# Two accumulators for the later stages of a graph network, and another order of the work around them

## The chip, the cores and the metric

The kernel runs on one core of a Trainium2 chip. The core's engines have queues of their own: PE multiplies matrices, DVE (VectorE), ACT (ScalarE) and POOL (GpSimd) work element by element, and SP only starts DMAs. They meet through semaphores. Each engine has a sequencer that reads its queue, does the register work and hands the instructions to the engine; the profile writes its operations as DVEq, PEq and so on. The metric is the time of one execution on the device in microseconds.

## The reference

Two graph layers with residuals over 3125 nodes with 32 features and 53125 edges, sorted by destination. The first makes a weight matrix for every edge; the second is a two-layer mean aggregation (SAGE):

```python
h = jnp.maximum(_layernorm(x, axis=-1), 0.0)
x = x + _L0_gnn_ref(h, edge_index, edge_attr_4, edge_attr_32, ...)   # edge MLP -> products -> segment_sum
                                                                     # + SI_SCALE * (h @ si)
h = jnp.maximum(_layernorm(x, axis=-1), 0.0)
x = x + _L1_gnn_ref(h, edge_index, ...)
# _L1_gnn_ref: h1 = relu(mean_agg(h) @ W1_l + b1 + h @ W1_r)
#              out = mean_agg(h1) @ W2_l + b2 + h1 @ W2_r
# mean_agg(v) = segment_sum(v[src], dst) / max(degree, 1)
```

## The kernel before

**Prologue.** DMAs bring the inputs; DVE normalizes x to h and works out, for each group of edges, where its destinations begin. PE transposes h, ACT copies the result to h_t and lays out the weights W2 and their bias (`w2_ready`). DVE splits the bias into three bfloat16 parts (L1017 and L1020), which SP's DMAs put into `bias_rows` (L433). PE then multiplies h_t with the small matrix `si` (L766, 25 matmuls), DVE adds the result to x, and the main loop begins.

**Main loop (ph 0).** The 425 tiles of 125 edges form 85 groups of 5. POOL gathers the source rows, PE makes the edges' weights (L776, L790, L792), DVE multiplies and sums them to messages (L1085 to L1106), PE adds them up per window of destinations (L819) and DVE adds the window to `acc` (L1054). On the side, the loop keeps for the first 75 groups a table of counts, `adjacency`, as bytes: source column by destination.

**Later stages (ph 1 and 2).** Each phase is one mean aggregation. h is split into three bfloat16 `parts`. The 75 kept groups form 15 units of 5. For each unit, the adjacency bytes are widened to bfloat16 in five pieces, four by ACT (L685) and piece 2 by DVE (`widen`, L1191). PE multiplies all pieces with the parts (`apply`, L865, 25 matmuls) into one of three PSUM banks. DVE then loads the unit's places into registers (L1201) and adds the result to `acc` in 15 pieces, three for each group (`add_window`, L1227), at columns that stand in those registers. Units 0 to 2 and 12 to 14 are written out, units 3 to 11 are a loop. The ten groups that are not kept form a batch, gathered by POOL and summed by PE (L881), and added in two halves of 15 pieces (`batch`), between units 11 and 12. The additions may touch the same columns of `acc`, so each waits for the one before it:

```python
if before is not None:
    dve.wait_ge(sem_of[ph - 1], before + m)
elif m:
    dve.wait_ge(sem_of[ph - 1], m)
to = acc[0:rows, bass.ds(at, w)]
```

**Between the phases.** After the main loop, PE transposes `acc` (L750), DVE adds to x and normalizes again. After phase 1, DVE multiplies `acc` with the inverse degree in seven chunks (L1319), PE makes h1 (L897) and from it y (L901: both halves of sage2, padded to 128 columns), DVE copies y's left half to h (L1328), adds its right half to x (L1331), and splits h into parts. After phase 2, PE transposes `acc` once more and DVE writes the output.

What sets the order is the text: each engine runs its own instructions in the order in which they are written, and the waits do the rest.

Of the kernel before, what the change touches and what calls it, by code (L numbers as in the profile page):

```python
# [27 lines left out]
TILE = 125  # L28
# [17 lines left out]
NQ = len(QS)  # L46
# [12 lines left out]
BANKS = 3  # L59
BEFORE = 12  # L60
BATCH = GROUPS - KEPT
BATCH_TILES = BATCH * GROUP
# [33 lines left out]
def gnn(nc, x_in, src_in, dst_tiles_in, dst_groups_in, ef_t_in, sh_in, w1_in, b1_in, w2_in, si0_in, si1_in,  # L96
        sage1_in, sage1_b_in, sage2_in, sage2_b_in, const_in, columns_in, out):
    ctx = ExitStack()
    with ctx:
# [3 lines left out]
        def sem(name):  # L103
            return ctx.enter_context(nc.semaphore(name))
# [104 lines left out]
        batch_hot = sb("batch_hot", [TILE, BATCH, GROUP, MOST_W])  # L209
        inv_deg = sb("inv_deg", [ROWS, NODES])  # L210
        h1_t = sb("h1_t", [HID1, NODES])
        xc = sb("xc", [TILE, BLOCKS, FEAT])
# [96 lines left out]
        batch_added = [sem(f"batch_added{ph}") for ph in (1, 2)]  # L309
        moved = [sem(f"moved{ph}") for ph in (1, 2)]  # L310
        ef_in = [sem(f"ef_in{s}") for s in range(2)]
        hid_summed = sem("hid_summed")
# [147 lines left out]
        def _(pool):  # L460
# [47 lines left out]
            for ph in (1, 2):  # L508
                if ph == 1:
                    gps.memset(batch_src[:, :], 0).then_inc(cleared, 1)  # L510
                    pool.wait_ge(sums_turned[0], BLOCKS // TURNED)
                else:
                    pool.wait_ge(sage1_summed, -(-NODES // CHUNK))
                gps.memset(acc[0:ROWS, :], 0.0).then_inc(cleared, 1)  # L514

                def gather_batch(v, nb, ph=ph):

                    pool.wait_ge(batch_src_ready[ph - 1], nb)
                    pool.wait_ge(batch_free[ph - 1], nb)
                    pool.wait_ge(table_in[ph], 16)  # L520
                    pool.nop(nofuse=True)
                    for t in range(BATCH_TILES):
                        pool.indirect_dma_start(  # L523
                            out=batch_rows[:, t // GROUP, t % GROUP, :], out_offset=None, in_=tables[ph],
                            in_offset=bass.IndirectOffsetOnAxis(ap=batch_src[:, t:t + 1], axis=0),
                        ).then_inc(batch_in[ph - 1][t // (2 * GROUP)], 16)

                over_batches(pool, n_pass, gather_batch)

        @block.scalar  # L530
        def _(act):
# [147 lines left out]
            for ph in (1, 2):  # L679
# [32 lines left out]
                if ph == 1:  # L712
# [7 lines left out]
                    last.then_inc(h1_ready, 1)  # L720
                    act.wait_ge(y_ready, 1)
                    act.dma_start(tables[2].rearrange("(p b) f -> p b f", b=BLOCKS), h[:, :, :]
# [5 lines left out]
        def _(pe):  # L728
# [30 lines left out]
            pe.wait_ge(filled, 1)  # L759
            pe.wait_ge(w2_ready, 1)  # L760
            pe.wait_ge(bias_in, 2 * PARTS * 16)
            pe.wait_ge(h_t_ready[0], 1)
            pe.wait_ge(spread_read, 1)
            pe.wait_ge(si_scaled, 1)
            for b in range(BLOCKS):
                last = nc.tensor.matmul(psum[:TILE, SI_BANKS[b // 16], (b % 16) * FEAT:(b % 16 + 1) * FEAT],  # L766
                                        of_block(h_t, b), si[:, :], start=True, stop=True)
            last.then_inc(si_summed, 1)
            for ph in range(3):
                def hidden(group):  # L770
# [81 lines left out]
                else:  # L852
# [18 lines left out]
                    def sum_batch(v, nb, ph=ph):  # L871

                        pe.wait_ge(batch_hot_ready[ph - 1], nb)
                        for g in range(BATCH):
                            if g % 2 == 0:
# [15 lines left out]
                    if ph == 1:  # L891
# [8 lines left out]
                        for b in range(BLOCKS):  # L900
                            last = nc.tensor.matmul(psum[:TILE, b // 4, (b % 4) * 128:(b % 4 + 1) * 128],  # L901
                                                    of_block(h1_t, b), sage2[:, :], start=True, stop=True)
                            if b % 4 == 3 or b == BLOCKS - 1:
                                last.then_inc(y_summed, 1)
                        pe.wait_ge(y_left, 1)
                    else:
                        pe.wait_ge(late_added[1], (UNITS - BEFORE) * ADDS)
                        turn_sums(1)

        @block.vector  # L910
        def _(dve):
# [65 lines left out]
            vec.tensor_copy(numbers[:, :], number_f)  # L977
            vec.tensor_copy(more_passes[:, :], span_f[:, :]).then_inc(span_ready, 1)
            dve.wait_ge(graph_in, GRAPH_IN)
            vec.tensor_copy(src_f[:, :], src_all.bitcast(I32))  # L980
# [22 lines left out]
            done(last)  # L1003
            dve.wait_ge(par_in, PAR_IN)
            vec.tensor_scalar(si[:, :], si[:, :], float(SI_SCALE), None, ALU.mult).then_inc(si_scaled, 1)
            dve.wait_ge(filled, 1)
# [7 lines left out]
            done(vec.tensor_copy(steps_row[:, :], steps_f[:, :]))  # L1014
            dve.wait_ge(w2_ready, 1)
            for k in range(PARTS):
                vec.tensor_copy(bias_parts[:, k, :], bias_left[:, :]).then_inc(bias_split, 1)  # L1017
                dve.wait_ge(bias_split, 2 * k + 1)
                if k + 1 < PARTS:
                    vec.tensor_tensor(bias_left[:, :], bias_left[:, :], bias_parts[:, k, :],  # L1020
                                      ALU.subtract).then_inc(bias_split, 1)
                    dve.wait_ge(bias_split, 2 * k + 2)
            dve.wait_ge(si_summed, 1)
# [105 lines left out]
            def messages(group):  # L1129
# [13 lines left out]
                edge_hots(group(0), 2)  # L1143

            for ph in range(3):
                if ph == 0:
# [11 lines left out]
                    over_groups(dve, n_pass, lead, messages, end, place_windows)  # L1158

                    for k in range(BLOCKS // TURNED):  # L1160
                        a, z = k * TURNED, (k + 1) * TURNED
# [12 lines left out]
                    dve.wait_ge(h_ready[1], 1)  # L1174
                else:
                    top, mid, lowest = (parts[:, :, k * FEAT:(k + 1) * FEAT] for k in range(PARTS))
                    if ph == 2:
                        dve.wait_ge(y_ready, 1)
                    for p in range(PIECES):
                        a, z = p * PIECE, (p + 1) * PIECE  # L1180
                        done(vec.tensor_copy(top[:, a:z, :], h[:, a:z, :]))
                        done(vec.tensor_tensor(xc[:, a:z, :], h[:, a:z, :], top[:, a:z, :], ALU.subtract))
# [4 lines left out]
                    def widen(u, again, ph=ph):  # L1187

                        if again:
                            dve.wait_ge(applied[ph - 1], u * PIECES + (3 - PIECES))  # L1190
                        vec.tensor_copy(piece[2][:, :, :], adjacency[:, bass.ds(u * UNIT, UNIT), 2 * PIECE * CW:  # L1191
                                                                      3 * PIECE * CW]).then_inc(dve_pieces[ph - 1], 1)

# [36 lines left out]
                    dve.wait_ge(counts_kept, n_pass * (KEPT * NQ))  # L1230
                    widen(0, False)
                    vec.tensor_copy(rel[:, :, :], rel0[:, :, :])
# [79 lines left out]
                    over_units(dve, unit, middle)  # L1312
                    dve.wait_ge(late_added[ph - 1], (UNITS - BEFORE) * ADDS)
                    if ph == 1:
                        dve.wait_ge(inv_deg_in, 16)

                        for a in range(0, NODES, CHUNK):
                            z = min(a + CHUNK, NODES)
                            vec.tensor_tensor(acc[0:ROWS, a:z], acc[0:ROWS, a:z], inv_deg[:, a:z],  # L1319
                                              ALU.mult).then_inc(mean_ready, 1)  # L1320
# [3 lines left out]
                        y = [(a, z, psum[:TILE, a // 4, 0:(z - a) * 128].rearrange("p (b f) -> p b f", f=128))  # L1324
                             for a, z in ((a, min(a + 4, BLOCKS)) for a in range(0, BLOCKS, 4))]
                        for k, (a, z, got) in enumerate(y):
                            dve.wait_ge(y_summed, k + 1)
                            last = vec.tensor_copy(h[:, a:z, :], got[:, :, 0:FEAT])  # L1328
                        last.then_inc(y_ready, 1)
                        for a, z, got in y:  # L1330
                            last = vec.tensor_tensor(x[:, a:z, :], x[:, a:z, :], got[:, :, FEAT:2 * FEAT], ALU.add)  # L1331
                        last.then_inc(y_left, 1)
                    else:
# [47 lines left out]
```

## Time and profile before

| | us |
|---|---|
| median of 3 runs | 1057.4 (1056.68 to 1057.84) |
| the profiled execution, its own time | 1054.73 |
| its span | 1053.0 |
| PE, DVE, ACT, POOL busy | 651.4, 755.4, 588.1, 541.3 |

The span divides into a prologue of about 51 us, the main loop to 618.6 us, phase 1 to 825.5 us, the step to phase 2 up to 860 us, phase 2 to 1038.9 us and the output. Shares of busy time are an average over these stages: DVE is busy 72% of the span, nearly always in the main loop and under half of the time in phases 1 and 2. An idle time in the rows ("[0.30 <-DVE acc L1227]") is that of the engine just before the instruction, with what ended it.

### The profile page before, as it was taken

What the parts mean: (1) busy time and instruction counts of PE and PEld (TensorE: products, weight loads), DVE (VectorE), ACT (ScalarE), POOL (GpSimd) and SP (SyncE); (2) the same over time, 40 slices, a digit from 0 to 9 for tenths busy, and PEclk for the clock granted to TensorE, in tenths of its full rate; (3) what the DMA queues carried; (4) which work ended last, traced back from release to release, by engine and by line L of the source; (5) the groups of instructions that cost most, each with busy time, mean ns of one, the idle gap of its engine ahead of it and who ended that gap; (6) DMA issues with size and microseconds to landing.
All of it is one profiled execution on the core that took longest, in us unless ns stands there. A gap on an engine that the chain in (4) does not pass through costs nothing.

```text
span 1053.0 us, 19183 instructions
## 1 busy us (share of the span) xinstructions
PE 651.4 (62%) x3836; PEld 412.8 (39%) x3837; DVE 755.4 (72%) x1962; ACT 588.1 (56%) x1440; POOL 541.3 (51%) x566
## 2 busy tenths in 40 slices
PE   2568778788777878777877845453542556453512
PEld 1434444444444444444444543232331434232402
DVE  6289999999999999999999976433323363334233
ACT  2068887878877887877885424544421265354200
POOL 2367777777777777777777714750000137600000
PEclk9588998988999898999898756666665666666665
DMA  3011111111111111111111102000000000000000
GB/s 105 13 28 26 27 25 24 24 25 24 25 25 21 25 24 24 25 24 25 25 26 27 22 2 69 14 12 0 0 1 1 1 21 14 13 0 0 2 0 16
DMA packets 27943, 21.12 MB, mean 20 GB/s; under 512 B 12490, under 2 KB 26965, under 8 KB 27800
## 3 DMA queue, kind: packets, MB, share of 16 engines
q0 software_dynamic: 16800, 8.64, 5.5%
q1 hardware_dynamic: 9724, 10.17, 3.9%
q10 hardware_dynamic: 1372, 1.82, 0.6%
q8 instruction: 15, 0.25, 0.1%
q14 instruction: 32, 0.26, 0.1%
HBM read 18.96 MB, written 1.61 MB: 20 GB/s over the span
## 4 chain that ended last, share of the span: by engine, by line
DVE 51%; issue 22%; DVEq 17%; PE 8%; DMA 1%; SPq 0%; ACT 0%; ACTq 0%
DVE column_hot L1123 9%; DVE prod L1089 9%; DVE acc L1227 8%; DVE prod L1087 6%; DVEq L1227 6%; DVEq L1201 4%; PE psum L865 3%; DVE piece L1191 2%; DVE msg L1099 2%; DVEq L1212 2%; DVE dprod L1061 2%; DVE prod L1085 2%; DVE acc L1054 1%; DVE factors L1070 1%; DVEq L1123 1%
## 5 line engine op out<-in xcount | busy, mean ns | idle before, releaser
L498 POOL DMA_INDIRECT gath<-table,src_slot x425 | 435.5, 1025 | 165.1 <-issue 125.3
L865 PE MATMUL psum<-piece,parts 125*128 125x260 bf16 x750 | 147.1, 381 | 187.0 <-DVE piece L1191 172.5
L1227 DVE TENSOR_TENSOR acc<-acc,psum 96x20 f32 (+3 forms) x510 | 85.8, 168 | 224.0 <-DVE acc L1227 127.5
L685 ACT CAST piece<-adjacency 128x1300 bf16 (+1 forms) x120 | 144.4, 1271 | 138.1 <-PE psum L865 137.9
L865 PEld LDWEIGHTS psum<-piece,parts 125*128 125x128 bf16 x750 | 97.6, 134 | 235.6 <-DVE piece L1191 172.0
L1099 DVE TENSOR_REDUCE msg<-prod 125x240 f32<-125x1920 f32 x85 | 181.7, 2138 | 1.0
L806 PE MATMUL psum<-column_hot,row_hot 125*128 125x500 bf16 (+1 forms) x375 | 123.9, 399 | 60.7 <-ACT adjacency L637 57.2
L637 ACT CAST adjacency<-psum 128x500 f32 (+3 forms) x225 | 114.2, 508 | 79.2 <-PE psum L806 79.2
L792 PE MATMUL psum<-w,hid 64*125 64x256 f32 x850 | 153.0, 398 | 0.0
L819 PE MATMUL psum<-hot,msg 125*96 125x48 f32 x850 | 95.3, 263 | 61.0 <-DVE acc L1054 36.4
L523 POOL DMA_INDIRECT batch_rows<-table,batch_src x100 | 94.4, 944 | 65.7 <-DVEq L1234 35.9
L1123 DVE TENSOR_SCALAR column_hot<-columns,key 125x500 bf16<-125x500 int16 (+1 forms) x375 | 117.6, 345 | 0.0
L819 PEld LDWEIGHTS psum<-hot,msg 125*96 125x96 f32 x850 | 86.6, 178 | 77.3 <-issue 62.2
L600 ACT ACTIVATE distance<-const,dst_rel 125x48 f32<-125x48 f32 x425 | 104.8, 324 | 0.0
L1089 DVE TENSOR_TENSOR prod<-psum,factors 125x960 f32<-125x960 f32 x85 | 97.0, 1141 | 0.0
L626 ACT ACTIVATE row_distance<-columns,src_p 125x128 bf16<-125x128 int16 x300 | 94.9, 389 | 0.0
L792 PEld LDWEIGHTS psum<-w,hid 64*125 64x125 f32 x850 | 83.0, 201 | 12.3 <-issue 2.7
L806 PEld LDWEIGHTS psum<-column_hot,row_hot 125*128 125x128 bf16 x375 | 31.7, 106 | 139.9 <-issue 105.4
L776 PE MATMUL psum<-ef,w 128*128 128x375 f32 x170 | 84.3, 583 | 1.4 <-ACT hid L595 1.4
L595 ACT ACTIVATE hid<-psum,b 128x375 f32<-128x375 f32 x85 | 48.7, 572 | 61.9 <-PE psum L776 35.8
L790 PE MATMUL psum<-bias_rows,bias_ones 64*125 64x256 bf16 x425 | 79.7, 311 | 3.5 <-DVE prod L1089 3.5
L514 POOL MEMSET acc<- 96x3173 f32 x2 | 5.5, 2740 | 134.6 <-PE psum L897 128.5
(147 smaller groups left out, 679.9 us busy)
## 6 DMA issues: line engine op xcount, KB each, us to landing
gath<-table,src_slot POOLq DMA_INDIRECT x425
ef<-in_ef_t_dram SPq DMA_DIRECT2D x85, 46.9 KB
ef<-in_ef_t_dram SPq DMA_DIRECT2D x85, 31.2 KB
batch_rows<-table,batch_src POOLq DMA_INDIRECT x100, 2.4
table<-h ACTq DMA_DIRECT2D x3, 390.6 KB
inv_deg<-inv_row SPq DMA_DIRECT2D x1, 1171.9 KB, 6.8
sh_all<-in_sh_dram SPq DMA_DIRECT2D x1, 830.1 KB
x<-in_x_dram SPq DMA_DIRECT2D x1, 390.6 KB
```

The source lines that it names most:

```text
L498: pool.indirect_dma_start(out=gath[r][:, t, :], out_offset=None, in_=tables[0], in_offset=bass.IndirectOffsetOnAxis(ap=src_slot[r][:, t:t ...
L600: last = nc.scalar.activation(to[:, t, :], iota[:TILE, :], ACT.Abs, bias=dst_rel[:, bass.ds(i * GROUP + t, 1)])
L637: nc.scalar.copy(adjacency[:, bass.ds(i, 1), :].rearrange("p g (b w) -> p (g b) w", w=CW)[:, :, off:off + w], counts_ps[:, 0:BLOCKS * w].r ...
L685: nc.scalar.copy(piece[p][:, :, :], adjacency[:, bass.ds(u * UNIT, UNIT), p * PIECE * CW: (p + 1) * PIECE * CW]).then_inc(act_pieces[ph - ...
L792: last = nc.tensor.matmul(weights_ps[s][:, t, :], hid[s][half:half + HID0, at * TILE:(at + 1) * TILE], w2[half:half + HID0, :], start=Fals ...
L806: last = nc.tensor.matmul(counts_ps[:, 0:BLOCKS * w], row_hot[s][:, t, :], column_hot[s][:, t, 0:BLOCKS * w], start=(t == tiles[0]), stop= ...
L819: last = nc.tensor.matmul(window_ps, msg[s][:, t, :], hot[r][:, t, :], start=(t == 0), stop=(t == GROUP - 1))
L865: last = nc.tensor.matmul(applied_ps[c], parts[:, p * PIECE + b, :], piece[p][0:TILE, :, b * CW:(b + 1) * CW], start=(p == 0 and b == 0), ...
L1089: vec.tensor_tensor(prod[:, 3:6, :, :, :].rearrange("p m t o i -> p (m t o i)"), w4[:, 3:4, :, :].to_broadcast([TILE, 3, GROUP, 64]), spre ...
L1099: vec.tensor_reduce(msg[s][:, :, 0:SUMS].rearrange("p t (c o) -> p c t o", c=PATHS), prod[:, :, :, :, :], AX_X, ALU.add).then_inc(products ...
L1123: last = vec.tensor_scalar(column_hot[s][:, t, 0:BLOCKS * w], columns[:TILE, 0:BLOCKS * w], key_of[:, bass.ds(i * GROUP + t, 1)], None, AL ...
L1227: vec.tensor_tensor(to, to, windows[0:rows, g, off:off + w], ALU.add).then_inc(sem_of[ph - 1], 1)
```

## The change

- A second accumulator, `acc_odd`. Additions alternate between `acc` and `acc_odd`, and each waits for the one two back. POOL clears `acc_odd` before each phase. At the end of each phase, seven additions merge it into `acc`.
- In the prologue, DVE scales `si` and splits the bias ahead of its other set-up; PE's si matmuls no longer wait for the bias.
- DVE's first widening of each phase moves ahead: before the turned sums (phase 1), and before y (phase 2).
- y is made with 64 columns, in five banks of five blocks; DVE copies and splits each fifth as it comes. The addition to x moves behind the split.

```diff
@@ prologue, PE @@
-            pe.wait_ge(w2_ready, 1)
-            pe.wait_ge(bias_in, 2 * PARTS * 16)
             pe.wait_ge(h_t_ready[0], 1)
             pe.wait_ge(spread_read, 1)
             pe.wait_ge(si_scaled, 1)
...
             last.then_inc(si_summed, 1)
+            pe.wait_ge(w2_ready, 1)
+            pe.wait_ge(bias_in, 2 * PARTS * 16)
@@ clearing, POOL @@
                     gps.memset(batch_src[:, :], 0).then_inc(cleared, 1)
+                    gps.memset(acc_odd[:, :], 0.0)
                     pool.wait_ge(sums_turned[0], BLOCKS // TURNED)
                 else:
+                    pool.wait_ge(merged[0], -(-NODES // CHUNK))
+                    gps.memset(acc_odd[:, :], 0.0)
                     pool.wait_ge(sage1_summed, -(-NODES // CHUNK))
@@ y, PE @@
-                            last = nc.tensor.matmul(psum[:TILE, b // 4, (b % 4) * 128:(b % 4 + 1) * 128],
-                                                    of_block(h1_t, b), sage2[:, :], start=True, stop=True)
-                            if b % 4 == 3 or b == BLOCKS - 1:
+                            at = b % PIECE * 2 * FEAT
+                            last = nc.tensor.matmul(psum[:TILE, Y_BANK + b // PIECE, at:at + 2 * FEAT],
+                                                    of_block(h1_t, b), sage2[:, 0:2 * FEAT], start=True, stop=True)
+                            if b % PIECE == PIECE - 1:
                                 last.then_inc(y_summed, 1)
-                        pe.wait_ge(y_left, 1)
                     else:
-                        pe.wait_ge(late_added[1], (UNITS - BEFORE) * ADDS)
+                        pe.wait_ge(merged[1], -(-NODES // CHUNK))
                         turn_sums(1)
@@ between the phases, DVE @@
+                    dve.wait_ge(counts_kept, n_pass * (KEPT * NQ))
+                    widen_piece(0, 0)
                     for k in range(BLOCKS // TURNED):
...
+                    if ph == 2:
+                        widen_piece(0, 1)
...
+                        if ph == 2:
+                            got = psum[:TILE, Y_BANK + p, 0:PIECE * 2 * FEAT].rearrange("p (b f) -> p b f", f=2 * FEAT)
+                            dve.wait_ge(y_summed, p + 1)
+                            vec.tensor_copy(h[:, a:z, :], got[:, :, 0:FEAT]).then_inc(y_ready, 1)
+                            dve.wait_ge(y_ready, p + 1)
@@ add_window, DVE @@
                         if before is not None:
-                            dve.wait_ge(sem_of[ph - 1], before + m)
-                        elif m:
-                            dve.wait_ge(sem_of[ph - 1], m)
-                        to = acc[0:rows, bass.ds(at, w)]
+                            dve.wait_ge(sem_of[ph - 1], before + max(m - 1, 0))
+                        elif m > 1:
+                            dve.wait_ge(sem_of[ph - 1], m - 1)
+                        to = (acc, acc_odd)[m % 2][0:rows, bass.ds(at, w)]
@@ end of a phase, DVE @@
                     dve.wait_ge(late_added[ph - 1], (UNITS - BEFORE) * ADDS)
+                    for a in range(0, NODES, CHUNK):
+                        z = min(a + CHUNK, NODES)
+                        vec.tensor_tensor(acc[0:ROWS, a:z], acc[0:ROWS, a:z], acc_odd[:, a:z], ALU.add
+                                          ).then_inc(merged[ph - 1], 1)
```

How the instructions stand now: DVE in the prologue, from the end of the work on spans (`more_passes`) on. Before, the scaling of `si` and the splitting of the bias stand behind the set-up of the keys:

```order
L978 CAST more_passes<-span_f 1x1
L980 CAST src_f<-src_pad 125x425 [waits graph_in]
...
L1001 SCALAR_TENSOR_TENSOR key<-rel,key 125x85
L1005 TENSOR_SCALAR si<-si 32x32 [waits par_in,step_dve]
L323 TENSOR_LOAD more_passes [waits span_ready,filled]
...
L1014 CAST steps_row<-steps_f 1x85 [waits step_dve]
L1017 CAST bias_parts<-bias_left 1x256 [waits w2_ready,step_dve]
L1020 TENSOR_TENSOR bias_left<-bias_left,bias_parts 1x256 [waits bias_split]
```

And now:

```order
L986 CAST more_passes<-span_f 1x1
L988 TENSOR_SCALAR si<-si 32x32 [waits par_in]
L991 CAST bias_parts<-bias_left 1x256 [waits w2_ready]
L994 TENSOR_TENSOR bias_left<-bias_left,bias_parts 1x256 [waits bias_split]
...
L998 CAST src_f<-src_pad 125x425 [waits graph_in,bias_split]
L999 CAST dst_f<-dst_raw 125x425
...
L1030 CAST steps_row<-steps_f 1x85 [waits step_dve]
L1033 TENSOR_TENSOR x<-x,psum 125x512 [waits si_summed,step_dve]
```

The splitting moved ahead of about twenty instructions, and a wait for ACT's layout of W2 (`w2_ready`) moved with it.

DVE in a looped unit, where `steps_row` holds the unit's places and `sums_added1` counts the additions of phase 1. Before, the first additions:

```order
L1223 REGISTER_ALU [waits applied1]
L1227 REGISTER_ALU [waits sums_added1]
L1227 ISA
L1227 TENSOR_TENSOR acc<-acc,psum 96x20
L1223 REGISTER_ALU
L1227 REGISTER_ALU [waits sums_added1]
L1227 REGISTER_ALU
L1227 ISA
L1227 TENSOR_TENSOR acc<-acc,psum 96x20
```

And now, from the first addition to the third:

```order
L1246 REGISTER_ALU [waits sums_added1]
L1246 ISA
L1246 TENSOR_TENSOR acc<-acc,psum 96x20
L1246 REGISTER_ALU [waits sums_added1]
L1246 REGISTER_ALU
L1246 ISA
L1246 TENSOR_TENSOR acc_odd<-acc_odd,psum 96x20
L1242 REGISTER_ALU
L1246 REGISTER_ALU [waits sums_added1]
L1246 REGISTER_ALU
L1246 ISA
L1246 TENSOR_TENSOR acc<-acc,psum 96x12
```

The instructions of an addition are the same, but the number that it waits for (worked out by L1242, earlier L1223) is that of the addition two back, and every second one writes `acc_odd`.

DVE from the end of phase 1 to phase 2. Before:

```order
L1319 TENSOR_TENSOR acc<-acc,inv_deg 96x500 [waits inv_deg_in,late_added1]
...
L1328 COPY h<-psum 125x32 [waits y_summed]
L1331 TENSOR_TENSOR x<-x,psum 125x128 x6
...
L1181 CAST parts<-h 125x5x32 [waits y_ready]
...
L1191 CAST piece<-adjacency 128x1300 [waits counts_kept]
L1232 COPY rel<-rel 125x450
```

And now:

```order
L1339 TENSOR_TENSOR acc<-acc,acc_odd 96x500 [waits late_added1]
...
L1347 TENSOR_TENSOR acc<-acc,inv_deg 96x500 [waits merged1,inv_deg_in]
...
L1155 CAST piece<-adjacency 128x1300 [waits step_dve]
L1199 COPY h<-psum 125x160 [waits y_summed]
L1201 CAST parts<-h 125x5x32 [waits y_ready]
...
L1253 TENSOR_TENSOR x<-x,psum 125x160 x5
L1255 COPY rel<-rel 125x450
```

The merging stands ahead of the multiplications, the widening ahead of y, and the additions to x behind the parts.

## Rows read from the trace of the kernel before

**Rows 1.** The page's chain of work that ended last, by engine
```profile
DVE 51%; issue 22%; DVEq 17%; PE 8%; DMA 1%; SPq 0%; ACT 0%; ACTq 0%
```

**Rows 2.** Busy time by stretch: length, PE, PEld, DVE, ACT, POOL, PEclk, DMA, GB/s
```profile
60.00:626.00 566.00, 439.13 (x2670) 262.29 (x2666) 557.90 (x1236) 424.30 (x1274) 422.73 (x413) 0.90 0.13 24
```

**Rows 3.** Timeline of the prologue: start, us, engine, line, operation, count, idle time before
```profile
21.77 0.36 DVE L980 CAST src_f<-src_pad 125x425 f32<-125x425 int32 x1
...
22.71 6.02 ACT L561 COPY h_t<-psum 32x500 f32<-32x500 f32 x7
...
32.03 0.28 DVE L1017 CAST bias_parts<-bias_left 1x256 bf16<-1x256 f32 x1
...
34.13 3.78 SPq L433 DMA_DIRECT2D bias_rows<-bias_parts  x6
...
39.32 11.84 PE L766 MATMUL psum<-si,h_t 32*125 32x32 f32 x50 [14.44 <-DMA bias_rows<-bias_parts]
```

**Rows 4.** Timeline between main loop and phase 1, DVE
```profile
620.31 0.17 DVE L1164 TENSOR_SCALAR degree<-psum 125x5 f32<-125x5 f32 x1 [1.53 <-PE psum L750]
...
639.74 1.50 DVE L1191 CAST piece<-adjacency 128x1300 bf16<-128x1300 uint8 x1
```

**Rows 5.** Timeline of phase 1: a unit's last addition, the next unit's first and last
```profile
662.51 0.16 DVE L1227 TENSOR_TENSOR acc<-acc,psum 96x12 f32 x1 [0.29 <-DVE acc L1227]
...
666.27 0.17 DVE L1227 TENSOR_TENSOR acc<-acc,psum 96x20 f32 x1 [2.18 <-PE psum L865]
...
672.42 0.16 DVE L1227 TENSOR_TENSOR acc<-acc,psum 96x12 f32 x1 [0.29 <-DVE acc L1227]
```

**Rows 6.** The same stretch, PE and ACT
```profile
664.15 5.21 PE L865 MATMUL psum<-piece,parts 125*128 125x260 bf16 x25 [4.68 <-DVE piece L1191]
...
666.61 4.80 ACT L685 CAST piece<-adjacency 128x1300 bf16 x4 [4.57 <-PE psum L865]
```

**Rows 7.** Chain of waits between two additions: start, us, what (DVEq: the sequencer)
```profile
666.48 0.04 DVEq L1227
666.55 0.04 DVEq L1227
666.63 0.06 DVEq L1227
...
666.74 0.18 DVE acc L1227
```

**Rows 8.** DVE's sequencer by line: operation, count, ns min/median/max, first and last start
```profile
L1227 DVEq ALU_OP  x782: 40/45/50, 646.3 to 1038.5; - x196
...
L1223 DVEq ALU_OP  x326: 40/45/50, 676.5 to 1007.0; - x163
```

**Rows 9.** Chain of waits in the main loop, one addition of a window (L1054)
```profile
302.62 0.07 issue
302.69 0.06 DVEq L1123
...
304.21 0.18 DVE acc L1054
```

**Rows 10.** Timeline from the end of phase 1 into phase 2
```profile
825.55 3.82 DVE L1319 TENSOR_TENSOR acc<-acc,inv_deg 96x500 f32<-96x500 f32 x7
...
834.03 12.04 PE L901 MATMUL psum<-sage,h_t 64*125 64x128 f32 x50 [0.80 <-ACT h_t L718]
...
846.22 1.37 DVE L1331 TENSOR_TENSOR x<-x,psum 125x128 f32<-125x128 f32 x7
...
847.00 7.15 ACT L685 CAST piece<-adjacency 128x1300 bf16<-128x1300 uint8 x6
...
854.00 1.50 DVE L1191 CAST piece<-adjacency 128x1300 bf16<-128x1300 uint8 x1
...
857.41 1.51 DVE L1191 CAST piece<-adjacency 128x1300 bf16<-128x1300 uint8 x1
...
860.72 0.17 DVE L1227 TENSOR_TENSOR acc<-acc,psum 96x20 f32 x1 [1.80 <-PE psum L865]
```

More of the change, by code:

```diff
@@ L60 @@
 BEFORE = 12
+Y_BANK = 3
 BATCH = GROUPS - KEPT
@@ L210, in gnn @@
         inv_deg = sb("inv_deg", [ROWS, NODES])
+        acc_odd = sb("acc_odd", [ROWS, ACC])
         h1_t = sb("h1_t", [HID1, NODES])
@@ L310, in gnn @@
         moved = [sem(f"moved{ph}") for ph in (1, 2)]
+        merged = [sem(f"merged{ph}") for ph in (1, 2)]
         ef_in = [sem(f"ef_in{s}") for s in range(2)]
@@ L720, in _ @@
                     last.then_inc(h1_ready, 1)
-                    act.wait_ge(y_ready, 1)
+                    act.wait_ge(y_ready, PIECES)
                     act.dma_start(tables[2].rearrange("(p b) f -> p b f", b=BLOCKS), h[:, :, :]
@@ L873, in sum_batch @@
                         pe.wait_ge(batch_hot_ready[ph - 1], nb)
+                        if ph == 2:
+                            pe.wait_ge(y_left, 1)
                         for g in range(BATCH):
@@ L978, in _ @@
             vec.tensor_copy(more_passes[:, :], span_f[:, :]).then_inc(span_ready, 1)
+            dve.wait_ge(par_in, PAR_IN)
+            vec.tensor_scalar(si[:, :], si[:, :], float(SI_SCALE), None, ALU.mult).then_inc(si_scaled, 1)
+            dve.wait_ge(w2_ready, 1)
+            for k in range(PARTS):
+                vec.tensor_copy(bias_parts[:, k, :], bias_left[:, :]).then_inc(bias_split, 1)
+                dve.wait_ge(bias_split, 2 * k + 1)
+                if k + 1 < PARTS:
+                    vec.tensor_tensor(bias_left[:, :], bias_left[:, :], bias_parts[:, k, :],
+                                      ALU.subtract).then_inc(bias_split, 1)
+                    dve.wait_ge(bias_split, 2 * k + 2)
             dve.wait_ge(graph_in, GRAPH_IN)
@@ L1003, in _ @@
             done(last)
-            dve.wait_ge(par_in, PAR_IN)
-            vec.tensor_scalar(si[:, :], si[:, :], float(SI_SCALE), None, ALU.mult).then_inc(si_scaled, 1)
             dve.wait_ge(filled, 1)
@@ L1014, in _ @@
             done(vec.tensor_copy(steps_row[:, :], steps_f[:, :]))
[L1015 to L1022, printed above, removed]
             dve.wait_ge(si_summed, 1)
@@ L1143, in messages, with widen_piece @@
                 edge_hots(group(0), 2)
+            def widen_piece(u, k):
+                vec.tensor_copy(piece[2][:, :, :], adjacency[:, bass.ds(u * UNIT, UNIT), 2 * PIECE * CW:3 * PIECE * CW]
+                                ).then_inc(dve_pieces[k], 1)
             for ph in range(3):
@@ L1175, in _ @@
                 else:
+                    if ph == 2:
+                        widen_piece(0, 1)
                     top, mid, lowest = (parts[:, :, k * FEAT:(k + 1) * FEAT] for k in range(PARTS))
-                    if ph == 2:
-                        dve.wait_ge(y_ready, 1)
                     for p in range(PIECES):
                         a, z = p * PIECE, (p + 1) * PIECE
+                        if ph == 2:
+                            got = psum[:TILE, Y_BANK + p, 0:PIECE * 2 * FEAT].rearrange("p (b f) -> p b f", f=2 * FEAT)
+                            dve.wait_ge(y_summed, p + 1)
+                            vec.tensor_copy(h[:, a:z, :], got[:, :, 0:FEAT]).then_inc(y_ready, 1)
+                            dve.wait_ge(y_ready, p + 1)
                         done(vec.tensor_copy(top[:, a:z, :], h[:, a:z, :]))
@@ L1190, in widen @@
                             dve.wait_ge(applied[ph - 1], u * PIECES + (3 - PIECES))
-                        vec.tensor_copy(piece[2][:, :, :], adjacency[:, bass.ds(u * UNIT, UNIT), 2 * PIECE * CW:
-                                                                      3 * PIECE * CW]).then_inc(dve_pieces[ph - 1], 1)
+                        widen_piece(u, ph - 1)
                     def placed(at):
@@ L1222, in add_window @@
                         if before is not None:
-                            dve.wait_ge(sem_of[ph - 1], before + m)
-                        elif m:
-                            dve.wait_ge(sem_of[ph - 1], m)
-                        to = acc[0:rows, bass.ds(at, w)]
+                            dve.wait_ge(sem_of[ph - 1], before + max(m - 1, 0))
+                        elif m > 1:
+                            dve.wait_ge(sem_of[ph - 1], m - 1)
+                        to = (acc, acc_odd)[m % 2][0:rows, bass.ds(at, w)]
                         vec.tensor_tensor(to, to, windows[0:rows, g, off:off + w], ALU.add
                                           ).then_inc(sem_of[ph - 1], 1)
-                    dve.wait_ge(counts_kept, n_pass * (KEPT * NQ))
-                    widen(0, False)
+                    if ph == 2:
+                        for p in range(PIECES):
+                            a, z = p * PIECE, (p + 1) * PIECE
+                            got = psum[:TILE, Y_BANK + p, 0:PIECE * 2 * FEAT].rearrange("p (b f) -> p b f", f=2 * FEAT)
+                            last = vec.tensor_tensor(x[:, a:z, :], x[:, a:z, :], got[:, :, FEAT:2 * FEAT], ALU.add)
+                        last.then_inc(y_left, 1)
                     vec.tensor_copy(rel[:, :, :], rel0[:, :, :])
@@ L1318, in _ @@
                             z = min(a + CHUNK, NODES)
+                            dve.wait_ge(merged[0], a // CHUNK + 1)
                             vec.tensor_tensor(acc[0:ROWS, a:z], acc[0:ROWS, a:z], inv_deg[:, a:z],
@@ L1322, in _ @@
                                                sage2_b[:, :].unsqueeze(1).to_broadcast([TILE, BLOCKS, FEAT]), ALU.add))
[L1324 to L1332, printed above, removed]
                     else:
```

## The prediction, made before the changed kernel ran

> **What bounds the kernel now.** I read the chain of waits first, then busy time by stretch, then each stage's timeline. The chain says which engine ends last: about half is DVE at work, a quarter more its sequencer and "issue" [rows 1]. The main loop holds no slack: DVE is busy 557.9 of 566 us [rows 2], so whatever moves its start moves its end by as much.
>
> Ahead of the loop, all engines wait for one thing. ACT has transposed h at 22.71 + 6.02 = 28.73, yet the si matmuls (L766) start at 39.32, released by the bias rows' DMA, whose source DVE splits only at 32.03, after its other set-up [rows 3]. Those matmuls run 11.84 us, then the loop begins.
>
> In the later stages (two phases of 15 units) look at what stands between two additions. A unit's 15 additions start over 672.42 - 666.27 = 6.15 us, that is 14 spacings of 0.44 us, while one addition occupies DVE 0.17 us [rows 5]. PE waits for DVE's piece (idle 4.68 us before its 25 matmuls), and ACT waits for PE [rows 6]: DVE's own order is the bound. The space between additions is sequencer work: after the previous addition ends, two ALU operations begin at 666.48 and 666.55, a fused operation at 666.63, and the addition starts at 666.74 [rows 7]. All of it waits, because the semaphore wait sits on the first ALU operation. The counts say nothing else is hidden: 782 ALU operations for 510 additions (one for the first of each group's three, two for the others), and one more per addition in the looped units (L1223), which today runs under the previous addition [rows 8].
>
> **The prologue.** The si matmuls no longer wait for the bias, whose split moves ahead of DVE's other set-up. They then wait for h_t at 28.73 (si's scaling follows 21.77 on DVE) [rows 3], so they start at about 28.8 instead of 39.3: **10.5 us earlier**. What could be late next: the split takes 34.13 - 32.03 = 2.1 us and starts when ACT has W2 ready, about 22.7; with 5.2 us from the first DMA issue to today's release, bias is in at 30.0, before the matmuls end at 40.6. DVE's own set-up, put back by the split and by up to 0.9 us of waiting for W2, ends at 35.0, also before 40.6. SP's edge loads behind the bias DMAs move up with them. Bounds: 9.5 to 10.6.
>
> **Loop to phase 1.** The first widening (1.50 us at 639.74) moves into DVE's idle 1.53 us before the turned sums come [rows 4]. That is **1.4 us** off, as 0.1 overlapped its successor; without that cover it would be 0. POOL's new clearing of acc_odd lies there too, under PE's transposes, and nobody waits for it until the second clearing.
>
> **The additions.** With two accumulators an addition waits for the one two back, so its sequencer work can run under the one before it. Does the sequencer run ahead? In the main loop it does: after L1054's fused operation 0.07 us pass for its dispatch, L1123's fused operation comes at 302.69, and L1054 itself executes at 304.21, 1.6 us later [rows 9]. So an addition will cost sequencer time: an ALU operation 0.075 (666.48 to 666.55), the fused one 0.06, the dispatch 0.07. First of a group's three: 0.20; the others 0.275; in looped units 0.075 more for 13 of 14, since L1223's operation comes out of its cover [rows 7 to 9].
> - Units written out (12 in both phases): 10 x 0.275 + 4 x 0.20 = 3.55 instead of 6.15, 2.6 each, 31.2 in all.
> - Looped units (18): 3.55 + 13 x 0.075 = 4.53, 1.62 each, 29.2.
> - Batch (56 spacings): one ALU operation less, 0.465 - 0.075 = 0.39 before, 0.275 after, 0.115 each, about 6.
> Sum **66.5 us**. The wait two back does not bind: it asks for 0.47 per two spacings (0.30 after the first's end, as today) and two cost at least 0.475.
>
> Neither end is shown by an alternating pair. Shortest: an ALU operation takes 0.045 [rows 8], two spacings never less than today's one, so 14 take 3.05 written out and 3.49 looped: gain 95. Longest: the dispatch stands on top of today's whole 0.26 from first operation to start: 0.33, 0.26 and 0.075 more: gain 40. I take 66.5, because rows 9 show dispatch and register work alternating as I add them.
>
> The Trainium skill ("VectorE: DVE Perf Modes", The DRAIN you can't avoid) says the opposite: DVE copies chained with a semaphore after each took as long as those without, so one should reduce operations, not semaphores. By that page the additions gain nothing. It is a rival below.
>
> **Merging.** Each phase now ends with seven additions of acc_odd to acc, of the shape of the seven multiplications by inv_deg, 3.82 us [rows 10]. DVE is the path at both places; behind it wait the multiplications and PE's matmuls (phase 1), PE's transposes (phase 2). **+3.8 twice.** Bound 3.5 to 4.5. POOL's second clearing of acc_odd runs beside the multiplications; PE, slower than these, would hide a stretch there.
>
> **Phase 1 to 2.** Before, y ends at 834.03 + 12.04 = 846.07; then DVE adds x (1.37), makes the parts, widens at 854.00, packs, widens unit 1's piece at 857.41, and adds first at 860.72 [rows 10]. Now each fifth of y is copied and split while PE makes the next; behind y's end stand one copy and one fifth of the parts (1.7), the x additions (1.2) and the packing (1.9, from 855.5): 850.9. But unit 1's widening also needs PE to have used unit 0's third piece, and ACT starts its pieces only once y is copied, 847.00, 1.2 each [rows 10]. Its second is ready at 849.4, PE then takes two pieces at 5.21 / 5 = 1.04 [rows 6]: 851.5. The first addition comes 3.3 later, at 854.8 to 855.3 with a slower clock: **5.5 us earlier** (4.5 to 6). Halving y's columns is costed at nothing: 50 passes with 32 columns took 11.84, with 128 columns 12.04 [rows 3, 10].
>
> **Sum.** -10.5 - 1.4 - 66.5 + 3.8 + 3.8 - 5.5 = -76.3. The profiled execution took 1054.7 us (span 1053.0), so 978.4; against the median of 1057.4, **981 us**. With the short and the long addition: 953 and 1008.
>
> **Rivals.**
> 1. *The gap is the engine's, not the wait's.* Additions stay at 0.44 us. For: each writes and reads small pieces, and today no two are seen close together. Against: rows 9, and the gap differs by 0.08 with one ALU operation more, which an engine's own pause would not. Left are -10.5 - 1.4 - 5.5 + 7.6: 1047.6. This is the skill's rule. Chance 0.07.
> 2. *PE and ACT become the bound.* ACT ends its four pieces 2.46 + 4.80 = 7.26 us after PE starts [rows 6]. A written-out unit would take 3.55 plus 3.76 (last addition to next unit's first, 662.51 to 666.27 [rows 5]), 7.3: just there. Should each of the 8 written-out units outside the batch's neighbourhood lose 1.3 us, 992. Looped units (8.3 or more) keep a margin. Chance 0.03, inside the range.
> 3. *Slower: the main loop runs at the low clock.* The si matmuls now follow PE's transposes after 4 us instead of 14.4 [rows 3], so the granted clock may rise elsewhere. PE is busy 439 of 566 us at a granted 0.90 [rows 2]; at 0.5 (1.2 GHz) that is 790, 224 us over, 2.6 per group of 85. From 30 groups on, the kernel is slower than before; all 85 give 1205. Against: the work after the si matmuls and its order are the same. Chance 0.02.
> 4. *The change doesn't do what it says.* Another condition holds the loop (gathers, edge loads), and rival 1 is true as well: about 1058. Chance 0.02.
>
> **How the numbers follow.** The forecast has 0.86, with rival 2 0.89 inside 953 to 1008. A measurement of this kernel can tell about 0.2% from no change. Faster: 0.86 + 0.03 + 0.07 = 0.96; same 0.02; slower 0.02.
>
> **What will show it.** si matmuls starting at 28.8; the loop's end earlier by as much; spacings of 0.20 and 0.275 (0.075 more in looped units); a last addition 3.8 us before the transposes; the first addition of phase 2 about 9 us after y. The forecast is wrong if spacings stay above 0.33, or if DVE is found waiting for PE before a unit's first addition.

## The result, and where the time went

The changed kernel takes **991.9 us** (median of four, 990.2 to 992.0) against 1057.0 for the kernel before on the same chip: a ratio of 0.938, 95% interval 0.936 to 0.940. That is 65.2 us gained where 76.3 were forecast; 981.0 was forecast, and 953 to 1008 as its range. The profiled execution took 990.2 us with a span of 988.5, 64.5 below the span of before.

The chain by engine, to hold beside [rows 1]:

```profile
DVE 44%; issue 22%; DVEq 16%; PE 12%; ACT 3%; DMA 1%; ACTq 0%; SPq 0%
```

DVE's share fell from 51 to 44%, yet DVE, its sequencer and "issue" are still four fifths of the chain, after nine tenths. The timeline of the prologue and of the loop's end (start, us, engine, line, operation, idle time before), where [rows 3, 4] stood:

```profile
24.55 3.79 SPq L436 DMA_DIRECT2D bias_rows<-bias_parts  x6
...
28.84 11.84 PE L770 MATMUL psum<-si,h_t 32*125 32x32 f32 x50 [4.07 <-issue]
```

```profile
608.71 0.21 DVE L1047 TENSOR_SCALAR base<-base 128x85 f32<-128x85 f32 x1
609.21 1.51 DVE L1155 CAST piece<-adjacency 128x1300 bf16<-128x1300 uint8 x1 [0.30 <-DVE base L1047]
610.64 0.15 DVE L1179 TENSOR_SCALAR degree<-psum 125x5 f32<-125x5 f32 x1
```

The si matmuls start 10.48 us earlier, as h_t allows. The loop's end (608.71) is 9.86 earlier; in this trace the way from the si matmuls to it is 0.6 longer. The widening fills the idle time ahead of the turned sums.

A written-out unit of phase 1, DVE's timeline, to hold beside [rows 5]:

```profile
642.73 0.17 DVE L1246 TENSOR_TENSOR acc<-acc,psum 96x20 f32 x1 [1.83 <-PE psum L871]
643.03 0.17 DVE L1246 TENSOR_TENSOR acc_odd<-acc_odd,psum 96x20 f32 x1
643.33 0.16 DVE L1246 TENSOR_TENSOR acc<-acc,psum 96x12 f32 x1
643.55 0.17 DVE L1246 TENSOR_TENSOR acc_odd<-acc_odd,psum 96x20 f32 x1
...
646.54 0.16 DVE L1246 TENSOR_TENSOR acc<-acc,psum 96x12 f32 x1
```

Fifteen additions start over 3.81 us instead of 6.15. And a looped unit of phase 2:

```profile
843.52 0.17 DVE L1246 TENSOR_TENSOR acc<-acc,psum 96x20 f32 x1 [2.46 <-PE psum L871]
843.82 0.17 DVE L1246 TENSOR_TENSOR acc_odd<-acc_odd,psum 96x20 f32 x1
844.19 0.17 DVE L1246 TENSOR_TENSOR acc<-acc,psum 96x12 f32 x1 [0.21 <-DVE acc_odd L1246]
844.50 0.17 DVE L1246 TENSOR_TENSOR acc_odd<-acc_odd,psum 96x20 f32 x1
...
848.35 0.16 DVE L1246 TENSOR_TENSOR acc<-acc,psum 96x12 f32 x1 [0.20 <-DVE acc_odd L1246]
```

4.83 us: every addition from the third on (0.37 and 0.31) carries one register operation more. Between two additions of the written-out unit the chain of waits reads (start, us, what), to hold beside [rows 7]:

```profile
642.73 0.09 DVE acc L1246
642.82 0.03 issue
642.84 0.04 DVEq L1246
642.89 0.03 issue
642.92 0.06 DVEq L1246
642.98 0.05 issue
643.03 0.09 DVE acc_odd L1246
```

Of the sequencer's two operations here, 642.84 is an ALU operation and 642.92 the fused one, which makes the address. The register work no longer waits for the addition's end. It begins while the addition runs (the chain leaves it after 0.09 of its 0.17 us), and the next one starts when the sequencer is done. The end of phase 1, to hold beside [rows 10]:

```profile
785.93 3.83 DVE L1339 TENSOR_TENSOR acc<-acc,acc_odd 96x500 f32<-96x500 f32 x7
789.68 3.82 DVE L1347 TENSOR_TENSOR acc<-acc,inv_deg 96x500 f32<-96x500 f32 x7
...
790.49 7.67 PE L905 MATMUL psum<-acc,sage 128*64 128x500 f32 x14 [10.99 <-DVE acc L1347]
...
798.96 11.93 PE L910 MATMUL psum<-sage,h_t 64*125 64x64 f32 x50 [0.80 <-ACT h_t L724]
...
817.00 1.51 DVE L1155 CAST piece<-adjacency 128x1300 bf16<-128x1300 uint8 x1 [1.29 <-PE psum L871]
...
820.30 0.17 DVE L1246 TENSOR_TENSOR acc<-acc,psum 96x20 f32 x1 [1.79 <-PE psum L871]
```

Cut at the same events, the two traces differ by:

| stretch | forecast | measured |
|---|---|---|
| to the main loop's end | -10.5 | -9.86 |
| loop to phase 1's first addition | -1.4 | -1.42 |
| additions, phase 1 (178.91 to 150.57) and 2 (177.96 to 150.12) | -66.5 | -28.34 - 27.84 = -56.2 |
| phase 1 to 2, without the merge (35.37 to 34.57 less 3.75) | -5.5 | -4.55 |
| merges | +3.8 + 3.8 | +3.75 + 3.76 |
| sum | -76.3 | -64.5 |

So one term carries most of the miss, 10.3 of 11.8 us: the additions gave 56 and not 66.5.

### The profile page after: what moved, and what is told of

It is laid out like the page before. It is cut to its first block, busy times and chain, and to the rows that moved or that the text cites. A ratio compares the mean times of both kernels' runs of the same rounds, so it can differ in the third digit from the quotient of the medians.

```text
span 988.5 us, 19172 instructions
## 1 busy us (share of the span) xinstructions
PE 646.6 (65%) x3836; PEld 409.6 (41%) x3837; DVE 763.3 (77%) x1972; ACT 588.1 (59%) x1440; POOL 547.7 (55%) x568
## 4 chain that ended last, share of the span: by engine, by line
DVE 44%; issue 22%; DVEq 16%; PE 12%; ACT 3%; DMA 1%; ACTq 0%; SPq 0%
DVE prod L1097 8%; DVE column_hot L1131 8%; DVE prod L1095 6%; DVEq L1220 5%; DVEq L1246 4%; PE psum L871 4%; DVE acc L1246 3%; DVE acc_odd L1246 3%; DVE msg L1107 2%; DVEq L1231 2%; DVE piece L1155 2%; DVE dprod L1069 2%; DVE acc L1062 1%; DVE prod L1093 1%; DVEq L1131 1%
## 5 line engine op out<-in xcount | busy, mean ns | idle before, releaser
L871 PE MATMUL psum<-piece,parts 125*128 125x260 bf16 x750 | 144.2, 376 | 138.8 <-DVE piece L1155 123.8
L1246 DVE TENSOR_TENSOR acc<-acc,psum 96x20 f32 (+3 forms) x272 | 45.6, 168 | 134.7 <-PE psum L871 60.5
L798 PEld LDWEIGHTS psum<-w,hid 64*125 64x125 f32 x850 | 82.8, 201 | 11.8 <-issue 2.7
L782 PE MATMUL psum<-ef,w 128*128 128x375 f32 x170 | 82.1, 569 | 1.4 <-ACT hid L601 1.4
L1095 DVE TENSOR_TENSOR prod<-psum,factors 125x640 f32<-125x640 f32 x85 | 68.6, 808 | 0.0
```

The costliest lines, as they stand in the source:

```text
L798: last = nc.tensor.matmul(weights_ps[s][:, t, :], hid[s][half:half + HID0, at * TILE:(at + 1) * TILE], w2[half:half + HID0, :], start=Fals ...
L871: last = nc.tensor.matmul(applied_ps[c], parts[:, p * PIECE + b, :], piece[p][0:TILE, :, b * CW:(b + 1) * CW], start=(p == 0 and b == 0), ...
L1095: vec.tensor_tensor(prod[:, 0:2, :, :, :].rearrange("p c t o i -> p (c t o i)"), w4[:, 0:2, :, :], spread_o(factors[:, 0:2, :, :].rearrang ...
```

## Experiments

The theory: an addition costs what DVE's sequencer does for it, and the wait for the addition before costs because this work is queued behind it. Against it stand the first rival (the gap is the engine's own) and the second (PE and ACT are late next at 7.26 us per unit).

**The wait alone.** In the changed kernel:

```
-  before + max(m - 1, 0)   /  elif m > 1: wait m - 1
+  before + m               /  elif m:     wait m
```

> The changed kernel with one thing undone: each addition again waits for the one before it; both accumulators, the merges, the prologue and the work between the stages stay as changed. If the wait is what set the spacing (an addition's register work begins only once the one before has ended), spacings return to 0.38 and 0.465 us and all 56.7 us that the additions gave come back: 991.9 + 56.7 = 1048.6, between 1046 and 1051. If two accumulators helped by keeping an addition from reading what the one before it has just written, the wait counts for nothing and it stays at 992.

Measured: 1048.7 us (ratio to before 0.992, interval 0.990 to 0.994). The chain has the old picture back, with two accumulators:

```profile
647.27 0.18 DVE acc_odd L1246
647.46 0.03 issue
647.48 0.04 DVEq L1246
647.53 0.03 issue
647.56 0.04 DVEq L1246
647.60 0.03 issue
647.63 0.06 DVEq L1246
647.70 0.05 issue
647.75 0.17 DVE acc L1246
```

This addition goes to another accumulator than the one before it, and still starts 0.48 us after it. The whole gain of the additions hangs on the wait; two accumulators without it are worth less than nothing, as the merges stay.

**One accumulator.** The same, and all additions to acc, no merge, no clearing of acc_odd.

> The changed kernel with one accumulator, each addition waiting for the one before it, so no merge and no clearing of a second one; prologue and work between the stages stay as changed. If the wait sets the spacing and the merges are on the path: the kernel with the wait undone less 2 x 3.85 us, 1048.6 - 7.7 = 1040.9. If the merges are hidden: 1048.6. If the gap between additions is the engine's own whatever the wait: 992 - 7.7 = 984.

Measured: 1040.9 us (0.985, 0.983 to 0.987). The merges cost 1048.7 - 1040.9 = 7.8 us, all on the path.

**The parts outside the additions.** The kernel before with the prologue's new order alone, and with the new order between the stages alone.

> The kernel before with the new order of the prologue alone (si scaled and the bias split ahead of VectorE's other set-up, the si matmuls before the wait for the bias rows). If nothing after the prologue gives any of it back: 10.5 us less at the loop's start and 9.9 at its end, as in the changed kernel's trace: 1057.0 - 9.9 = 1047.1. If the loop is held by gathers or edge loads: 1057.

Measured: 1046.6 us (0.991, 0.989 to 0.993), 10.7 below before (1057.3). In its trace the si matmuls start at 28.98 us and the loop ends at 609.92, 8.65 earlier than in the trace of before: single traces differ by up to 2.6 us in the length of this loop, so the gain is known to a microsecond or two.

> The kernel before with the new order between the stages alone (first widenings early, y made and split in fifths of ten blocks, y's columns halved): one accumulator, each addition waiting for the one before it, the prologue as before. By the two stretches of the traces -1.4 and -4.55: 1057.0 - 6.0 = 1051.0. If the clock of TensorE or ScalarE's pieces hide the second: 1055.6.

Measured: 1050.4 us (0.994, 0.992 to 0.996), 6.9 below. Its stretch from phase 1's last addition to phase 2's first is 30.15 us instead of 35.37, -5.2.

**Less register work.** In the changed kernel:

```
-  unit_column(words[m // NQ], m % NQ)
+  unit_column(words[m // NQ], 0)
```

> The changed kernel with one register operation less for each addition that is not the first of its group's three: it takes the first window's column, and leaves out the step that its own window adds to it, so those additions go to wrong places; counts, sizes and waits are the same. If an addition costs its sequencer's operations: about 0.08 us less for ten of a unit's fifteen, spacings of 0.21 throughout in written-out units (3.81 becomes 2.95) and 0.29 in looped ones, 30 x 0.81 = 24 us, 967. If the wait two back binds as soon as two spacings fall below 0.47, as today's trace has for one: written-out units stop at 3.3, 971. If the engine's own pace is what is left: 992.

Measured: 930.9 us (0.881, 0.880 to 0.883), far below every case. The kernel leaves out the steps to a group's second and third column, so its sums are not the reference's; it stands here for its time alone. The edit took more away than its expectation said: the three additions of a group now have the same column, so the second keeps one register operation and the third has none (332 ALU operations instead of 782, 210 fused ones instead of 510). Written-out units take 2.27 us instead of 3.81, looped ones 2.62 instead of 4.83. The timeline shows what that does:

```profile
643.15 0.17 DVE L1246 TENSOR_TENSOR acc<-acc,psum 96x20 f32 x1 [1.76 <-PE psum L871]
643.28 0.17 DVE L1246 TENSOR_TENSOR acc_odd<-acc_odd,psum 96x20 f32 x1
643.38 0.16 DVE L1246 TENSOR_TENSOR acc<-acc,psum 96x12 f32 x1
643.67 0.17 DVE L1246 TENSOR_TENSOR acc_odd<-acc_odd,psum 96x20 f32 x1
643.80 0.17 DVE L1246 TENSOR_TENSOR acc<-acc,psum 96x20 f32 x1
```

Spacings of 0.13, 0.10 and 0.29 us: with its register work gone an addition starts 0.10 us after another that lasts 0.17, and 0.06 after the end (643.32) of the one it waits for. So the engine asks for no gap, and the semaphore for little. The 0.29 is the first place where the wait two back does bind: the next group's register work starts only after 643.28 + 0.17.

The Trainium skill ("VectorE: DVE Perf Modes", The DRAIN you can't avoid) reports eight copies as slow without a semaphore after each as with one. Here the trace disagrees for additions whose columns come from registers: the wait alone was worth 56.8 us (1048.7 - 991.9). By the Trainium skill's same page, a "held" instruction starts only when every earlier one has finished (Two Vector instructions with no wait between them), and one that is not held starts earlier (The DRAIN you can't avoid); the rows above agree with the second, 0.10 apart at 0.17 each.

**Register work ahead of the wait.** One accumulator and the wait one back (the kernel of 1040.9), with the column put into a register before the wait:

```
+  dve.reg_mov(column[m % 2], at)
+  at = placed(dve.snap(column[m % 2], min_val=0, max_val=NODES))
   (then, as it was) wait for m additions; add
```

> The changed kernel with one accumulator and the wait one back, no merges (1040.9 as such), but each addition's column is put into a register ahead of that wait; behind it stands only the fused operation that makes the address. It costs one register operation more per addition. If what the wait one back costs is the register work queued behind it: the wait is over 0.20 us after the addition before began, the register work ahead of it then ends at 0.27, and the spacings become sequencer time with one operation more, 0.38 and 0.305 instead of 0.465 and 0.38; units written out 5.0 instead of 6.15, batches 0.08 less for each of 56, looped units 0.2 less as the wait's value comes out of its cover: 1040.9 - 13.6 - 4.7 - 3 = 1020. If the cost is the wait itself (an addition that must see the one before it ended): 1041, and up to 12 more for the added operation.

Measured: 1032.3 us (0.977, 0.975 to 0.978): 8.6 below the same kernel without the edit, though it does one operation more. In the chain the last addition of a group is followed by the next group's first, which has only the address behind its wait:

```profile
647.33 0.17 DVE acc L1247
647.51 0.03 issue
647.53 0.05 DVEq L1247
647.59 0.05 issue
647.63 0.07 DVE acc L1247
```

0.30 instead of 0.38, with the same wait: what costs is what stands behind it. The gain is 8.6 and not 21 for two reasons: the added operation took 0.10 to 0.13 us and not 0.06, so the other spacings are 0.42 to 0.45; and two loop turns of phase 1 began after gaps of 7.8 and 8.0 us where the others show 4.2 to 4.7. Why is open.

**Three accumulators.** An addition waits for the one three back; two merges per phase.

> The changed kernel with a third accumulator (it takes the place of h1_t's tile until that is written): an addition waits for the one three back, and each phase ends with two merges of 3.85 us instead of one. If the sequencer's operations set the spacing and the wait two back binds nowhere: spacings stay at 0.21 and 0.295, the looped units save one operation each that makes a wait's value (18 x 0.075), and the second merges stand on the path: 991.9 + 7.7 - 1.4 = 998. If the wait two back is part of what is left of the spacing: towards 0.17 per addition, 30 units x 1.4 to 2.4 less, 934 to 958.

Measured: 996.3 us (0.942, 0.940 to 0.944). The timeline shows the spacings unchanged:

```profile
644.24 0.17 DVE L1254 TENSOR_TENSOR acc<-acc,psum 96x20 f32 x1 [1.82 <-PE psum L879]
644.54 0.17 DVE L1254 TENSOR_TENSOR acc_odd<-acc_odd,psum 96x20 f32 x1
644.84 0.17 DVE L1254 TENSOR_TENSOR acc_third<-acc_third,psum 96x12 f32 x1
645.05 0.17 DVE L1254 TENSOR_TENSOR acc<-acc,psum 96x20 f32 x1
```

Looped units are 4.75 us instead of 4.83, the one register operation less that was expected. The wait two back binds nowhere in the changed kernel; a wait further back buys merges and little else.

**The looped units written out** (DVE's units 3 to 11; PE and ACT keep their loops).

> The changed kernel with VectorE's units 3 to 11 of each phase written out instead of a loop of three (TensorE and ScalarE keep their loops). If the looped units' longer spacing is the register operation that makes the wait's value, and their longer gap between units the operations that make addresses: 18 units lose 1.0 inside (4.83 to 3.81) and 0.8 between (4.36 to 3.55), 33 us, 959. If PE and ACT become the bound at 7.26 us per unit (the rival of the prediction): the written-out units' 7.4 is just above it, 960 to 962. If the code's greater length costs as much: 992.

Measured: 958.1 us (0.907, 0.905 to 0.908), as forecast to 1 us: units of 3.81 (4.16 where a stall falls in) with gaps of 3.40 to 3.77. PE and ACT did not become the bound.

**One load for a unit's five words.**

```
-  words = [unit_place(u, g) for g in range(UNIT)]        # five loads
+  words = values_load_multi(steps_row[0:1, u * UNIT : u * UNIT + UNIT])
```

> The changed kernel with a unit's five words of columns read into registers by one load instead of five, without the check of their range. The gap between a unit's last addition and the next unit's first is 3.4 to 4.6 us, in both kernels alike, and in the chain it is five loads of about 0.62 each, or a wait for PE that ends at the same moment. If it is the loads: 4 x 0.62 to 4 x 0.7 less, down to the widening's 1.5 and what follows, 30 x 2 to 2.6, 915 to 930. If PE and ACT are late next at 7.26 us per unit: looped units end at 7.26 instead of 9.15, written-out ones hardly move, 956. If PE's wait is what sets the gap today: 992.

Measured: 924.3 us (0.875, 0.874 to 0.877). The gap between written-out units fell from 3.40 to 1.54. The edit takes two things away, as the sequencer's operations on that line show, first in the changed kernel and then here (operation, count, ns min/median/max, first and last start):

```profile
L1220 DVEq FUSED_REGOPS  x240: 46/183/197, 632.2 to 966.1; - x120
L1220 DVEq TENSOR_LOAD <-steps_row x150: 296/302/321, 631.9 to 965.7; - x150
```

```profile
L1224 DVEq TENSOR_LOAD <-steps_row x30: 593/1185/1199, 633.4 to 898.9; - x30
```

Of the 0.62 us per word 0.30 were the load, and about 0.2 a fused operation that goes with the check of the word's range, which this edit leaves out. How much of the gain is the one load and how much the missing check, no run separates. In the changed kernel, as in the one before, the profile had put the idle time there (1.8 to 2.8 us) down to PE; it was the sequencer's loads and checks, and PE merely ended at about the same moment.

**All together, with the merge chunk by chunk** (each of the seven chunks merged and at once multiplied), then also one load for a batch half's eight words.

> The changed kernel with units 3 to 11 written out on VectorE, one load for a unit's five words, and at the end of phase 1 each chunk merged and multiplied in turn, so that PE's first matmul there waits for one merge instead of seven. If the sequencer is all that binds: units of 3.81 plus a gap of 1.75, 992 - 18 x 3.6 - 12 x 1.7 - 3.2 = 904. If PE and ACT bind at 7.26 us per unit: 992 - 34 - 2 - 3 = 953.

Measured: 896.0 us (0.848, 0.846 to 0.849). From a unit's last addition to the next unit's first the chain reads:

```profile
644.59 0.16 DVE acc L1258
644.76 1.08 DVEq L1228
645.84 0.07 DVE piece L1159
```

The load now ends under the widening, which is next in line: units of 5.3 us. With PE and ACT at 7.26 it would have been 953. Most of the 8 us below the forecast of 904 lies in the gaps, 1.53 us and not 1.75.

> The kernel with units 3 to 11 written out, one load for a unit's five words and merging chunk by chunk (896.0), and here also one load for the eight words of each half of a batch. A half's first addition comes 6.3 us after the last one of the half before it with VectorE idle, in which eight loads of about 0.62 lie. If it is these: 3 to 4 us less before each second half, 1 to 2 before each first one, where TensorE's sums end at about 706 and the addition starts at 708.1: 896 - 2 x 3.5 - 2 x 1.5 = 886. If the batch's gathers or TensorE end last there: 894 to 896.

Measured: **881.0 us** (0.834, 0.833 to 0.836). This version beats both kernels, the changed one by 11%. The first half's addition now waits for PE, the second half's follows the first's after 1.38 us instead of 6.35, a gain of 5.0 where 3 to 4 were expected.

## Why the prediction came out as it did

- **Prologue, loop to phase 1, merges**: right in place and size (-10.48 at the si matmuls, -1.42, +3.75 and +3.76; 10.7 and 7.8 by the runs). The 0.6 us by which the main loop grew is no cost of the change that these runs show: from the si matmuls to the loop's end it is 579.3 us in the trace of before, 579.9 here, 580.5 in the run with the new order between the stages alone, which keeps the old prologue, and up to 581.8 in the others.
- **Additions, the mechanism**: right. Register work runs under the addition before once the wait is two back; undoing the wait alone took 56.8 us back, and a wait three back changed no spacing. The step "the wait two back does not bind" held.
- **Additions, the size**: this term failed, 66.5 forecast, 56 measured. I had 0.075 per ALU operation, 0.06 for the fused one and 0.07 for the dispatch. The chain shows 0.06 and then 0.05 to the addition's start, and the next ALU operation of the chain, the second of two, begins 0.11 after that start; with 0.075 for the first, 0.035 are left. That is 0.085 and not 0.07 from fused operation to ALU operation, and 0.295 per addition instead of 0.275; with one ALU operation it makes 0.22, measured 0.21, instead of 0.20. A unit therefore gave 2.34 instead of 2.6 (12 units: 3.1 us missed) and 1.34 instead of 1.62 (18 units: 5.0 missed). The batch is the second mis-sized piece: its additions had stood 5.06 / 14 = 0.36 apart, not 0.39, so they gave 1.26 per half, 5.0 in all, instead of 6. I had given each one ALU operation; but of the 782 in [rows 8] the units take 750, and 32 are left for the 60 additions of the batch. Of the 1.2 us still missing the stalls described below make about half, by an estimate: in all they add some 0.6 us more to the changed kernel's units than to those of before.
- **Phase 1 to 2**: 4.55 instead of 5.5. From y's end to the first addition it is 820.30 - 810.89 = 9.41 us against 14.65 before, 5.24 gained; y itself took 0.1 less, but counted from the last addition and without the merge it started 0.8 us later, as the 14 matmuls ahead of it took 7.67 us instead of 6.86. Their first 3.5 us ran at a granted clock of 0.50 (1.2 GHz) after 10.99 us of idle PE, where before showed 0.58. In the other kernels they took from 6.98 to 8.41, and in the new order alone 6.98: that run gave 5.2, so the 0.8 us is no cost of the order.
- **Rival 1** (the engine's own gap) is refuted by the run with the wait undone and by additions 0.10 us apart. **Rival 2** was mispriced: PE and ACT do not need 7.26 us per unit, since ACT prepares the next unit's pieces while PE works; units of 5.3 us ran. **Rival 3** did not come: over 566 us of the main loop PE ran at a granted clock of 0.91, against 0.90 in [rows 2]. **Rival 4** fell with the 10.7 us of the prologue alone.

The range held because it left room for a dispatch cost that no row had shown, in both directions: the additions gave 56.2, between its 40 and 95.

## What to carry to other kernels

Where small operations of an engine depend on each other, look at what the sequencer has queued behind the wait, not only at the wait: register operations and address sums there cost more here than the operation itself (0.26 us from the first of them to the addition's start, against 0.17). A second accumulator moved them under the operation before it; after that they were the bound here, and the next gain is to have fewer of them: written-out loops, one load for many registers, no check of words that are known to be in range, columns shared between additions where they are the same. An idle time that the profile puts down to another engine is worth doubting when it is the same to 0.01 us in two kernels whose engines are otherwise shifted against each other.

## What the hardware showed that was not expected

- One load that fills five registers took 0.59 to 0.63 us in units 0, 4, 8 and 12 and 1.18 to 1.20 in all others, in both phases (runs of 924.3 and 896.0). A widening beside it is not what makes it long: in the run of 896.0 unit 4's load (594 ns) ran beside one, and unit 14's (1185 ns) beside none. A unit's words start 20 bytes behind those of the one before, so every fourth begins at a multiple of 16 bytes from the row's start. That this place is the cause no run shows. Eight words in one load took 0.60, and with it 15 us were saved over four batch halves (896.0 to 881.0).
- DVE starts additions 0.10 us apart although each lasts 0.17, if nothing stands between them (run of 930.9).
- DVE's sequencer stands still for 0.3 to 0.4 us now and then: in the kernel with units written out at 636.26, 648.81, 661.54, 675.01, 688.61 and 702.17. These five stretches last from 12.55 to 13.60 us, yet each holds 128 or 129 of the trace's records of DVE and its sequencer. What it waits for no run shows.
